# Layer 0: masked rows made uniform by a second contraction row in the mask's product, with a per-graph operand from GpSimd

**Profile.** How to read it: one execution, slowest core, us unless ns; L and a number is a source line. 1 busy time by engine, 2 the same in 40 slices (tenths; PEclk the granted TensorE clock), 3 DMA queues, 4 the chain that set the end, 5 groups by cost and what they waited for, 6 DMA issues and landing times.

```text
span 299.8 us, 6296 instructions; the slowest of 8 cores (295.0 to 299.8 us)
## 1 busy us (share of the span) xinstructions
PE 262.9 (88%) x1908; PEld 191.5 (64%) x1908; DVE 237.7 (79%) x742; ACT 209.9 (70%) x621; POOL 143.0 (48%) x270
## 2 busy tenths in 40 slices
PE   7676799999999999999989899997999998667830
PEld 6455577787777877777866565554766666545610
DVE  1667778868698696988888769997798997989871
ACT  2055787777778787696686647778878886687860
POOL 0005133163451725414268584447366556267885
PEclk9659999999999999999999999999999999999975
DMA  7999983000000000000011333333131132214311
GB/s 161 231 337 243 308 172 113 2 0 2 3 2 2 0 2 1 3 0 2 0 38 35 38 62 66 67 66 58 36 72 35 35 51 43 52 37 70 141 71 70
DMA packets 31169, 20.46 MB, mean 68 GB/s; under 512 B 26144, under 2 KB 27296, under 8 KB 30752
## 3 DMA queue, kind: packets, MB, share of 16 engines
q1 hardware_dynamic: 31136, 20.06, 28.0%
HBM read 11.67 MB, written 2.10 MB: 46 GB/s over the span
## 4 chain that ended last, share of the span: by engine, by line
issue 35%; POOLq 20%; POOL 18%; PE 18%; DVE 5%; DMA 2%; ACT 2%; SPq 0%; ACTq 0%; DVEq 0%
PE bank L86 12%; POOLq L821 4%; POOL s_x L343 3%; POOLq L340 3%; POOL a_xb L311 3%; POOL n_y L1369 3%; POOL a_w_raw L1338 3%; POOLq L326 2%; PE bank L1249 2%; POOLq L324 2%; POOLq L342 2%; PE bank L1255 2%; DMA a_w_raw<-in_w_qkv 2%; POOLq L816 2%; POOLq L338 2%
## 5 line engine op out<-in xcount | busy, mean ns | idle before, releaser
L398 ACT ACTIVATE bank<-bank,a_negmax 128x128 f32<-128x128 f32 x128 | 44.1, 351 | 20.0 <-DVE a_negmax L515 20.0
L323 POOL TENSOR_TENSOR a_gate<-a_exp_adj,s_adj 128x256 f32<-128x256 f32 x8 | 6.7, 835 | 76.1 <-ACT a_exp_adj L391 51.9
L86 PE MATMUL bank<-a_xt_hi,a_w_hi 128*128 128x256 f16 x128 | 36.9, 288 | 3.3 <-DVE a_w_lo L568 3.3
L527 DVE SCALAR_TENSOR_TENSOR a_prob<-bank,a_weight,a_gate 128x128 f32<-128x128 f32 x128 | 36.0, 343 | 1.1
L86 PE MATMUL bank<-a_xt_lo,a_w_hi 128*128 128x256 f16 x128 | 36.7, 287 | 0.0
L86 PE MATMUL bank<-a_xt_hi,a_w_lo 128*128 128x256 f16 x128 | 36.7, 286 | 0.0
L721 PE MATMUL bank<-a_w_out,a_ctx_t 128*128 128x256 f32 x128 | 30.8, 383 | 0.0
L398 ACT ACTIVATION_READ_ACCUMULATOR bank<-bank,a_negmax 128x1 f32 x128 | 27.7, 217 | 0.0
L515 DVE TENSOR_REDUCE a_negmax<-bank 128x4 f32<-128x512 f32 x32 | 20.6, 683 | 6.7 <-PE bank L683 6.4
L721 PEld LDWEIGHTS bank<-a_w_out,a_ctx_t 128*128 128x128 f32 x128 | 23.5, 193 | 3.1
L829 ACT ACTIVATE s_x<-n_y,n_shift,n_rstd 128x256 f32<-128x256 f32 x39 | 23.0, 591 | 2.5 <-POOL n_shift L823 2.5
(11 more groups left out here) (194 smaller groups left out, 785.2 us busy)
## 6 DMA issues: line engine op xcount, KB each, us to landing
a_xt<-in_xt SPq DMA_DIRECT2D x8, 256.0 KB, 16.3
s_x<-in_x SPq DMA_DIRECT2D x2, 1024.0 KB, 16.9
result<-s_x SPq DMA_DIRECT2D x7, 256.0 KB, 2.3
a_w_raw<-in_w_qkv SPq DMA_DIRECT2D x3, 512.0 KB, 6.5
s_adj_t<-in_adj_t SPq DMA_DIRECT2D x1, 1024.0 KB, 22.1
s_adj<-in_adj SPq DMA_DIRECT2D x1, 896.0 KB, 15.8
a_w_out<-in_w_out SPq DMA_DIRECT2D x1, 512.0 KB, 13.9
b_w_in<-in_w SPq DMA_DIRECT2D x1, 512.0 KB, 21.9
```

The costliest lines, as they stand in the source:

```text
L86: last = nc.tensor.matmul(dst, left[a][kt], right[b][kt], start=i == 0, stop=i == len(passes) - 1)
L398: last = nc.scalar.activation(block, block, ACT.Exp, bias=self.negmax[s][:, c:c + 1], accum_out=self.rowsum[s][:, c:c + 1])
L527: last = nc.vector.scalar_tensor_tensor(out=self.prob[s][:, c, :], in0=self.ps_score[s][:, c * N:(c + 1) * N], scalar=self.weight[s][:, c: ...
```

**Starting point.**

- timed runs: 299.99 to 537.22 us, median 537.07 us
- the profiled execution, its own time: 301.87 us
- its span, slowest core (core 3): 299.8 us
- spans of the 8 cores: 295.0 to 299.8 us
- busy: TensorE, VectorE, ScalarE, GpSimd: 88%, 79%, 70%, 48%
- TensorE granted clock, mean of core 3: 0.959

**Computes.**

```python
def _L0_gnn_ref(x, mask, adjacency_mat, distance_mat, W_qkv, W_out, b_out):   # both matrices are adj
    qkv = (x @ W_qkv).reshape(B, N, HEADS, 3, DIM_HEAD)                       # N 128, 8 heads of 64
    q, k, v = (jnp.transpose(qkv[..., i, :], (0, 2, 1, 3)) for i in range(3))
    dots = jnp.einsum('bhid,bhjd->bhij', q, k) * scale
    big = jnp.finfo(dots.dtype).max
    m2 = mask[:, None, :, None] & mask[:, None, None, :]
    dots = jnp.where(m2, dots, -big)
    attn = jax.nn.softmax(dots, axis=-1) * LA                                 # 0.33, as LG and LD
    adj = jnp.where(m2, adjacency_mat[:, None], 0.0)
    dist = jnp.where(m2, distance_mat[:, None], big)
    attn = attn + LG * adj + LD * jnp.exp(-dist)
    out = jnp.einsum('bhij,bhjd->bhid', attn, v)
    out = jnp.transpose(out, (0, 2, 1, 3)).reshape(B, N, HEADS * DIM_HEAD)
    return out @ W_out + b_out

x = _layernorm(x + _L0_gnn_ref(x, nodemask, adj, adj, ...), axis=-1)
x = _layernorm(x + _L1_gnn_ref(x, adj, L1_gnn_W), axis=-1)                    # layers 1 to 3: not touched
x = _layernorm(x + _L2_gnn_ref(...), axis=-1)
x = _layernorm(x + _L3_gnn_ref(...), axis=-1)
```

**Change tried.** The row factor goes: the reciprocal of the row sum is no longer multiplied by `row_lambda` (0.33 times the row's mask); 0.33 goes into the scale of V instead. `gate` is multiplied by the row's mask with no uniform part added. In exchange the product that starts the scores has a second contraction row for each graph and half: `minus_big` holds minus the huge number times the mask there, and the other operand is 1 where the row is masked, so that a masked row gets the same value in every column. That other operand, `rows`, depends on the graph: GpSimd makes it two graphs ahead into one of two buffers, and TensorE waits for it (`rows_made`) before the scores. The one-time mask tables move from VectorE to GpSimd, and the mask is loaded four times instead of twice.

```diff
--- before.py
+++ after.py
@@ -226,9 +226,11 @@
 
         self.mask_u8 = sb("mask_u8", [128, N], U8)
         self.mask = sb("mask", [G, N])
-        self.select = sb("select", [128, G], BF16)
+        self.select = sb("select", [128, G])
+        self.allowed = sb("allowed", [128, N], BF16)
+        self.rows = [sb(f"rows{p}", [128, N], BF16) for p in range(2)]
         self.minus_big = sb("minus_big", [128, N], BF16)
-        self.row_lambda, self.row_uniform = sb("row_lambda", [N, G]), sb("row_uniform", [N, G])
+        self.row_mask = sb("row_mask", [N, G])
         self.mask_rows_u8 = sb("mask_rows_u8", [N, G, N], U8)
         self.mask_rows = sb("mask_rows", [N, 2, N])
         self.exp_adj = sb("exp_adj", [N, 2, N])
...
@@ -274,8 +276,8 @@
             sp.dma_start(self.w_raw[:, i], d["w_qkv"][:, i]).then_inc(self.w_loaded[i], 16)
             if i == 0:
 
-                for s in range(2):
-                    sp.dma_start(self.mask_u8[64 * s:64 * s + G, :], d["nodemask"]).then_inc(self.mask_loaded, 16)
+                for s in range(4):
+                    sp.dma_start(self.mask_u8[32 * s:32 * s + G, :], d["nodemask"]).then_inc(self.mask_loaded, 16)
         sp.dma_start(self.xt[:, 1], d["xt"][1]).then_inc(self.xt_loaded[1], 16)
         sp.dma_start(self.mask_rows_u8[:], d["nodemask"].unsqueeze(0).to_broadcast([N, G, N])).then_inc(self.mask_rows_loaded, 16)
         sp.dma_start(sh.adj[:, 0:2, :], d["adj"][:, 0:2, :]).then_inc(self.adj_loaded[0], 16)
@@ -326,7 +328,7 @@
         pool.drain()
         for i in range(2):
             g = 2 * m + i
-            last = nc.gpsimd.tensor_scalar(gate[:, i, :], gate[:, i, :], self.row_lambda[:, g:g + 1], self.row_uniform[:, g:g + 1], ALU.mult, ALU.add)
+            last = nc.gpsimd.tensor_scalar(gate[:, i, :], gate[:, i, :], self.row_mask[:, g:g + 1], 1.0, ALU.mult, ALU.mult)
         last.then_inc(self.gate_done, 1)
 
     def root(self, pool, g):
@@ -342,8 +344,42 @@
         pool.drain()
         nc.gpsimd.tensor_scalar(self.sh.x[:, g, :], self.y[p][:], rstd, shift, ALU.mult, ALU.add).then_inc(self.ln_done, 1)
 
+    def mask_tables(self, pool):
+
+
+        nc = self.nc
+        pool.wait_ge(self.sh.ident_made, 1)
+        nc.gpsimd.memset(self.minus_big[:], 0.0)
+        nc.gpsimd.memset(self.allowed[:], 1.0)
+        pool.drain()
+        nc.gpsimd.tensor_tensor(self.select[:], self.sh.ident[:, 0:G], self.sh.ident[:, 32:32 + G], ALU.add)
+        pool.drain()
+        nc.gpsimd.tensor_tensor(self.select[:], self.select[:], self.sh.ident[:, 64:64 + G], ALU.add)
+        pool.drain()
+        nc.gpsimd.tensor_tensor(self.select[:], self.select[:], self.sh.ident[:, 96:96 + G], ALU.add)
+        pool.wait_ge(self.mask_loaded, 64)
+        pool.drain()
+        nc.gpsimd.tensor_copy(self.mask[:], self.mask_u8[0:G, :])
+        for s in range(2):
+            rows, more = slice(64 * s, 64 * s + G), slice(64 * s + 32, 64 * s + 32 + G)
+            pool.drain()
+            nc.gpsimd.tensor_scalar(self.minus_big[rows, :], self.mask_u8[rows, :], -1.0, BIG, ALU.add, ALU.mult)
+            pool.drain()
+            nc.gpsimd.tensor_scalar(self.minus_big[more, :], self.mask_u8[more, :], -BIG, 1.0, ALU.mult, ALU.mult)
+            pool.drain()
+            last = nc.gpsimd.tensor_scalar(self.allowed[more, :], self.mask_u8[more, :], -1.0, 1.0, ALU.mult, ALU.add)
+        last.then_inc(self.mask_made, 1)
+        pool.drain()
+        for g in range(2):
+            self.make_rows(pool, g)
+
+    def make_rows(self, pool, g):
+        wait(pool, self.scores, 2 * (g - 1))
+        self.nc.gpsimd.tensor_scalar(self.rows[g % 2][:], self.allowed[:], self.select[:, g:g + 1], 1.0, ALU.mult, ALU.mult).then_inc(self.rows_made, 1)
+
     def gpsimd_start(self, pool):
         self.constants(pool)
+        self.mask_tables(pool)
         self.make_gate(pool, 0)
         self.add_bias(pool, 0)
 
@@ -353,6 +389,8 @@
             self.make_gate(pool, m + 1)
         if r == 1 and m + 1 < PAIRS_OF_GRAPHS:
             self.add_bias(pool, m + 1)
+        if g + 2 < G:
+            self.make_rows(pool, g + 2)
         if g >= 1:
             self.root(pool, g - 1)
 
@@ -520,7 +558,6 @@
         nc, m, gg = self.nc, g // 2, g % 2
         dve.wait_ge(self.exp_done, 2 * g + s + 1)
         chain.link(nc.vector.reciprocal(self.weight[s][:], self.rowsum[s][:]))
-        chain.link(nc.vector.tensor_scalar(self.weight[s][:], self.weight[s][:], self.row_lambda[:, g:g + 1], None, ALU.mult))
         if gg == 0 and s == 0:
             dve.wait_ge(self.gate_done, m + 1)
         for c in range(HEAD_PAIRS):
@@ -560,7 +597,7 @@
         chain.link(nc.vector.tensor_scalar(self.w_scale[:, at], self.w_max[:, at], HEADROOM, TINY, ALU.mult, ALU.max))
         nc.vector.reciprocal(self.w_inverse[:, at], self.w_scale[:, at]).then_inc(self.w_scaled, 1)
 
-        chain.link(nc.vector.tensor_scalar(self.w_back[:, at], self.w_scale[:, at], SCALE if i == Q else 1.0, None, ALU.mult))
+        chain.link(nc.vector.tensor_scalar(self.w_back[:, at], self.w_scale[:, at], (SCALE, 1.0, LAMBDA)[i], None, ALU.mult))
 
     def copy_w_lo(self, dve, number):
         nc, (part, columns) = self.nc, WEIGHT_ORDER[number]
@@ -570,7 +607,6 @@
 
     def vector_start(self, dve, chain):
         nc = self.nc
-        nc.vector.memset(self.minus_big[:], 0.0)
         self.magnitude_x(dve, 0)
         self.largest_x(dve, 0)
         self.scale_x(dve, chain, 0)
@@ -588,13 +624,6 @@
         self.copy_w_lo(dve, 2)
         self.copy_w_lo(dve, 3)
 
-        dve.wait_ge(self.mask_loaded, 32)
-        chain.link(nc.vector.tensor_copy(self.mask[:], self.mask_u8[0:G, :]))
-        for s in range(2):
-            rows = slice(64 * s, 64 * s + G)
-            nc.vector.tensor_scalar(self.minus_big[rows, :], self.mask_u8[rows, :], -1.0, BIG, ALU.add, ALU.mult)
-        dve.wait_ge(self.sh.ident_made, 1)
-        nc.vector.tensor_tensor(self.select[:], self.sh.ident[:, 0:G], self.sh.ident[:, 64:64 + G], ALU.add).then_inc(self.mask_made, 1)
         self.magnitude_x(dve, 1)
         self.magnitude_w(dve, V)
         self.largest_x(dve, 1)
@@ -605,8 +634,7 @@
         self.scale_back(dve, 1, slice(0, 3))
 
         dve.wait_ge(self.mask_turned, 1)
-        nc.vector.tensor_scalar(self.row_lambda[:], self.ps_prob_t[0][:, 0:G], LAMBDA, None, ALU.mult)
-        nc.vector.tensor_scalar(self.row_uniform[:], self.ps_prob_t[0][:, 0:G], -LAMBDA / N, LAMBDA / N, ALU.mult, ALU.add).then_inc(self.tables, 1)
+        nc.vector.tensor_copy(self.row_mask[:], self.ps_prob_t[0][:, 0:G]).then_inc(self.tables, 1)
         dve.wait_ge(self.tables, 1)
         self.copy_x_lo(dve, 1)
         self.copy_w_lo(dve, 4)
@@ -674,9 +702,10 @@
         pe.wait_ge(self.proj_sb, 1 + PIECE_ORDER.index((m, KB)))
 
         wait(pe, self.attn, 2 * g)
+        pe.wait_ge(self.rows_made, g + 1)
         half = lambda s: slice(64 * s, 64 * s + 64)
         for s in range(2):
-            nc.tensor.matmul(self.ps_score[s][:], self.select[half(s), g:g + 1].to_broadcast([64, 128]),
+            nc.tensor.matmul(self.ps_score[s][:], self.rows[g % 2][half(s), :],
                              self.minus_big[half(s), :].unsqueeze(1).to_broadcast([64, HEAD_PAIRS, N]), start=True, stop=True)
         for c in range(HEAD_PAIRS):
             for s in range(2):
```

More of the change, by code:

```diff
@@ L259, in __init__ @@
         self.adj_loaded = [sem(f"adj_loaded{i}") for i in range(2)]
-        (self.mask_made, self.mask_turned, self.tables, self.w_most_done, self.x_most_done, self.w_scaled, self.w_hi_done, self.w_ready, self.x_scaled, self.back_done,
+        (self.mask_made, self.rows_made, self.mask_turned, self.tables, self.w_most_done, self.x_most_done, self.w_scaled, self.w_hi_done, self.w_ready, self.x_scaled, self.back_done,
          self.xt_hi_done, self.xt_lo_done) = map(
-            sem, "mask_made mask_turned tables w_most_done x_most_done w_scaled w_hi_done w_ready x_scaled back_done xt_hi_done xt_lo_done".split())
+            sem, "mask_made rows_made mask_turned tables w_most_done x_most_done w_scaled w_hi_done w_ready x_scaled back_done xt_hi_done xt_lo_done".split())
         (self.proj_done, self.proj_sb, self.scores, self.max_done, self.exp_done, self.attn, self.turned, self.turned_sb, self.ctx_done,
```

**Estimate beforehand.** The prediction took TensorE to pace layer 0's attention stage, without slack. From the 299.8 us span it added 19.6 us for seven operand waits and took off 1.5 us for VectorE's factor: 318 us, range 310 to 324.

**Outcome.** Run time went up by 6.2%.

The changed kernel takes 318.54 us (median of 4 runs, 317.56 to 319.01). Against 299.84 and 299.99 us for the kernel before the ratio is 1.0617, with a 95% interval of 1.0571 to 1.0663: slower by 6%. The 537.07 us that stands as the median before comes from two disturbed runs, 537.07 and 537.22 us, and disturbed runs of any kernel are left out of the times and ratios given from here on. In 25 further runs of the kernel before, the time lay between 298.92 and 303.31 us, with a median of 300.57.

A forecast was written before the change was run, and what follows sets the result against it.

The forecast's parts named there:

- The mechanism: Attention stage, layer 0: even graphs' scores wait for GpSimd's operand, made behind the pair's gate, which waits for ScalarE's exponential.
- the direction: Whole kernel: slower, with chances of 0.91 for slower, 0.07 for within 2% and 0.02 for faster.
- each wait: TensorE before even graphs' scores: a stall of 2.7 us, 3.3 at the last pair; summed as 7 x 2.8 = 19.6 us.
- the clock behind a wait: TensorE in the attention stage: taken at the full granted clock from 60 to 100 us; no clock term in the sum.
- the factor taken from VectorE: Attention stage: 279 ns removed twice a graph, credited with 1.5 us of TensorE's 2.4 us of waits for attention.
- the level of 299.8 us: Starting time of the sum: the span of 299.8 us, with 318 us given on the level of the profiled execution.
- TensorE paces the attention stage and has no slack: Layer 0, 60 to 100 us: TensorE busy 40.00 of 40 us, VectorE 31.77, GpSimd 18.38; making TensorE wait lengthens the stage.
- graphs 2, 4, ... 14 would be hit and the odd ones not: Attention stage: seven stalls at even graphs; odd graphs' operands follow only the bias addition and should be in time.
- the start-up tables: Kernel start: the tables leave VectorE for an idle GpSimd, at about no change.
- the chain: Gate end at 99.14, 0.17 us drain or issue, about 0.45 for the operand, a handover; scores near 99.85 instead of 97.17.
- The strongest way to the other side: Attention stage: idle GpSimd has operands ready, VectorE's shorter chain closes TensorE's waits; about 298 us; within 2% had chance 0.07.

**Why the prediction came out as it did.**

The cause of the measured outcome is that the operand of the scores stands behind the pair's gate in GpSimd's program. With that order alone reversed, all other work of the change kept, the kernel took 299.34 us in place of 318.54, a ratio of 0.9948 (0.9910 to 0.9985) to the kernel before. GpSimd has time to spare, busy for 16.17 of 40 us; but its program is in order, the gate at its head waits for ScalarE's exponential at the end of a slot, and the operand needed first waits with it.

The mechanism was forecast, and so was the direction. What failed are terms of the sum: each wait was priced at 2.7 to 3.3 us and cost 2.3 to 2.8; the clock behind a wait was put at nothing, without a reason, and cost 1.4 to 1.7 us behind the first wait alone; the factor taken from VectorE was credited with 1.5 us and is worth about 0.8; and the level of 299.8 us was a span, set beside a median of 537.07 us without a word on which of the two the time before is. Point by point:

- That TensorE paces the attention stage and has no slack was right. It was busy for 40.00 of 40 us before and for 35.53 after. With one more GpSimd operation of 0.37 us and its drain put between gate and operand, the kernel took 325.11 us, and the time from the scores of an odd graph to those of the next, even one grew by 0.53 us, from 11.35 to 11.88.
- That graphs 2, 4, ... 14 would be hit and the odd ones not was right: TensorE waited for the operand seven times, 16.7 us in all. That the start-up tables could move to GpSimd at about no change was right as well: the first scores start at 22.6 us before and 23.0 us after (medians of the eight cores).
- The size of a wait was put too high. The prediction said 2.7 us, 3.3 at the last pair and 19.6 in all; the seven distances from the scores of an odd graph to those of the next one grew by 16.9 us, 2.4 each (core 0). It took the chain from the rows before: 0.88 us for the gate's last pass over two graphs, 0.17 us to the operand, and half of 0.88 for the operand. The pass measured 0.72 us; the operand followed it at once (106.50 us, where the pass ends at 106.53) and measured 0.37 us; the handover to TensorE was 0.15 us, where 0.09 was allowed. Of 2.7 us that leaves 2.3 (2.98 from the start of the gate to the scores, less the 0.68 that stood there before). The new pass takes one column and a constant where the old one took two columns, and the operand is bf16 where the pass is float32; how much of the difference each makes was not tried.
- A term was missing: TensorE's clock. Behind the first wait the granted clock fell to 0.50, the lower of its two levels (1.2 GHz), for some 3 us, and on core 0 the distance from graph 2 to 3 grew by 1.64 us; on four of the eight cores a later wait brought a second fall of about the same cost. With the operand late for the first pair alone the kernel took 303.17 us and the fall was there on all eight cores; with no operand late it was on none, so the wait brings it. The chain of the sum held waits alone. Without this term a wait of 2.76 us is priced at 2.8 us and costs 4.4 here.
- The gain by VectorE was credited with 1.5 us. With the factor put back into the kernel that has its operands in time, the kernel took 300.25 us; the stage was 0.8 us longer on core 0, 0.14 at its start and 0.63 at its end, and the run 0.9 us longer, which the times alone don't resolve. A factor of 279 ns twice a graph is 8.9 us of VectorE's time, of which about a tenth is seen: between graphs 2 and 14 no distance changed by more than 0.05 us. The changed kernel's distance from graph 14 to 15 is 1.03 us shorter than before; part of that is not the factor, since without it and with the operands in time it was 0.65 us shorter (7.74 against 8.39). That the late scores of graph 14 give the other engines time to catch up fits the remaining 0.4 us, and was not tried.
- That the predicted 318 us and the measured 318.54 us agree within 1 us is partly luck, as misses cancel: the waits were priced 2.7 us too dear, and the clock's 1.6 us, about 3.1 on four of the cores, was left out. The sum was also made on the span of one core, the slowest before, which grew by 16.0 us only (299.8 to 315.8), as that core had begun its scores late, at 26.77 us; the median of the cores' spans grew by 17.5 us, from 296.1 to 313.6. And a span is not the time of a run: the profiled execution before took 301.87 us with a span of 299.8, the one after 317.56 us with 315.8. That 299.8 is also what the kernel before takes in its shorter runs (299.84 and 299.99 us) is chance.
- The level is the step on which the size of the forecast change hangs. It was set at 299.8 us, and the prediction did not square this with the median of 537.07 us that stood beside it. Read against that median the same 318 us is a time 41% lower, and the kernel was 6% slower: 27 runs of the kernel before lie between 298.92 and 303.31 us. Why two others took 537.07 and 537.22 us was not tried and stays open.
- The strongest way to the other side was that the operands turn out ready in time, for about 298 us. They were not, though GpSimd was idle for half the stage; but the time named for that case was about right, 299.34 us with the order reversed.

The method of reading that carried the forecast stands in the Trainium skill, "Perfetto Trace Analysis", section "Optimization Strategy": find the gaps on the engine that paces the stretch, the semaphore each waits for, and what updates it. The trace agrees: the gaps of 2.23 us before the scores end 0.15 us behind one GpSimd operation. The same page, section "Identifying the Most-Contended Engine", warns that matmul busy time is no good measure of how close TensorE is to its roofline. Here the two measures differ as well (weight loads were busy for 31.74 of the same 40 us), but for the question asked, whether a wait would be taken up, the 40.00 us gave the right answer.

**What to carry to other kernels.**

Before a small operation is given to an idle engine, look at what stands ahead of it in that engine's program and at what that waits for; the busy share says nothing about it. An operand that the pacing engine needs goes ahead of work that waits for another engine's late result, as here, where one move of two lines was worth 19 us. And price a new wait on TensorE with what its clock may do behind it, not by its length alone.

**What the runs showed of the hardware.**

The half-clock spells were not expected. At full clock the eight matmuls of an output product (L750) took 1.89 us in the changed kernel; behind the first wait of 2.76 us they took 3.56 us, and a stretch there shows 0.50. Core 2 of the changed kernel, the timeline and the busy time by stretch:

```profile
41.41 0.39 PE L708 MATMUL bank<-a_minus_big,a_rows 64*128 64x512 bf16 x2 [2.76 <-POOL a_rows L378]
...
42.80 3.56 PE L750 MATMUL bank<-a_w_out,a_ctx_t 128*128 128x256 f32 x8
```

```profile
43.00:46.00 3.00, 3.00 (x9) 2.31 (x8) 1.99 (x7) 2.56 (x15) 0.00 (x0) 0.50 0.70 176
```

In this kernel each core has five waits of some 2.2 us behind the first. Of these 40, 36 were passed at full clock and four brought a spell, on cores 1, 3, 5 and 6. The last wait, 2.75 to 2.78 us, brought one on core 7 alone. With one more operation in the chain the middle waits were 2.76 us, as long as the first here, and 15 of the 40 brought a spell, of 1.6 to 2.9 us each by the distance that follows. So the longer wait came with more spells, but its length alone does not tell where a spell comes; what else does, these runs leave open. The Trainium skill, "TensorE: Matmul & The Clock Gate", section "Wait — 56ns, not 53.3ns?", states that back-to-back matmuls start N / 1.2 GHz apart at the lower level and N / 2.4 GHz plus 2.5 ns at the upper. The traces agree with it: products of 256 columns start 0.21 to 0.22 us apart where the kernel before has its low clock (19.97, 20.18, 20.40 us on its core 3), and 0.11 us apart at full clock (46.20, 46.31 us on core 2 of the changed kernel).
